# Reordering one step of a five-engine pipeline, and pairing the ninth taps of its convolution

### What is the reference?

```python
hidden = einsum('bchw,oc->bohw', gn(x), w_hidden)           # 64 -> 304 channels
hdw = conv3x3_depthwise(hidden, w_dw)
q, k, v, v_value = split(hdw, 4)                             # 76 channels each
qf, kf = rfft2(patch(q)), rfft2(patch(k))
vf = rd(rfft2(patch(v)) * fft_param)
qka = abs(rd(qf * kf));  v_a, v_p = abs(vf), angle(vf)
qf, kf = rd(qf), rd(kf);  qkp = angle(qf) - angle(kf)
out1 = layernorm(irfft2(v_a * exp(1j * qkp)))
out2 = layernorm(irfft2(qka * exp(1j * v_p)))
out3 = layernorm(irfft2(qka * exp(1j * qkp)))
x = x + einsum('bchw,oc->bohw', concat(v_value * out1, v_value * out2, v_value * out3), w_proj)
```

### What was edited?

VectorE's list in a step becomes rows, guard, products, deviations, residual, normalisation, spectra, variances. ScalarE squares the guarded spectra and the deviations ahead of evacuating the convolution, takes the logarithm of the norms after the second evacuation and the root after the fourth. GpSimd adds norms and logarithms ahead of multiplying the deviations. `n2` and `root` get two buffers. On TensorE two blocks of the convolution go together: four full-row matmuls for each, then the two ninth taps, one on rows 0 to 63 and one on rows 64 to 127 (its weights are laid on both halves). The four blocks use banks 0, 1, 4 and 0. The loads of a row of patches are issued one row earlier, ahead of the stores.

```diff
-        n2 = carve(NF2, 3 * SBN).rearrange("p (a n) -> p a n", a=3)
+        n2 = carve(NF2, 2 * 3 * SBN).rearrange("p (k a n) -> p k a n", k=2, a=3)
-        root = carve(NF2, SBN)
+        root = carve(NF2, 2 * SBN).rearrange("p (k n) -> p k n", k=2)
+        conv_bank = (0, 1, 4, 0)
...
+                def turn(i, k, more):
+                    if more:
+                        sp.wait_ge(yp_done, b * PROWS + i * 2 + (k + 1))
+                        load_rows(i * 2 + (k + 1))
+                    store_rows(i * 2 + (k - 2), k)
+                    sp.wait_ge(st_sems[k], b * 512 + i * 32)
+                    load_residual(i * 2 + k, k)
...
-                sp.wait_ge(yp_done, b * PROWS + 1)
-                load_rows(1)
-                with sp.Fori(1, PROWS // 2) as i:
+                for j in (1, 2):
+                    sp.wait_ge(yp_done, b * PROWS + j)
+                    load_rows(j)
+                with sp.Fori(1, PROWS // 2 - 1) as i:
                     for k in range(2):
-                        sp.wait_ge(yp_done, b * PROWS + i * 2 + k)
-                        load_rows(i * 2 + k)
-                        store_rows(i * 2 + (k - 2), k)
-                        sp.wait_ge(st_sems[k], b * 512 + i * 32)
-                        load_residual(i * 2 + k, k)
+                        turn(i, k, True)
+                for k in range(2):
+                    turn(PROWS // 2 - 1, k, k == 0)
...
-                def conv(n, t, row):
+                def conv(n, t, row, pair):
                     k = (t // SBROW) % 2
-                    if t % SBROW == 0:
+                    if t % SBROW == 0 and pair == 0:
                         pe.wait_ge(yp_done, b * PROWS + row + 1)
-                    for q in range(BLK):
-                        if 4 * t + q >= 2:
-                            pe.wait_ge(hdw_done, b * 4 * NSB + 4 * n + (q - 1))
-                        c0 = HW * (q // 2) + 32 * (t % SBROW) + 16 * (q % 2)
-                        o = psum[:, q % 2, 0:E4]
-                        def pixels(half, a, dx):
-                            return ynorm[0:64 * half, k, a, c0 + dx:c0 + dx + 16, :].rearrange("p w r -> p (w r)")
+                    def pixels(q, rows, a, dx):
+                        at = HW * (q // 2) + 32 * (t % SBROW) + 16 * (q % 2) + dx
+                        return ynorm[rows, k, a, at:at + 16, :].rearrange("p w r -> p (w r)")
+                    for h in range(2):
+                        q = 2 * pair + h
+                        o = psum[:, conv_bank[q], 0:E4]
+                        if q < 2 and t >= 1:
+                            pe.wait_ge(hdw_done, b * 4 * NSB + 4 * n - 2 * q)
+                        if q == 2 and t >= 1:
+                            pe.wait_ge(ft_done, b * USES + use(n - 1, t - 1, 5) + 1)
+                        if q == 3:
+                            pe.wait_ge(hdw_done, b * 4 * NSB + 4 * n + 1)
                         for dx in range(3):
-                            mm(o, pixels(2, 0, dx), WA[:, dx, :], start=(dx == 0), stop=False)
-                        mm(o, pixels(2, 1, 0), WB[:, 0, :], start=False, stop=False)
-                        mm(o, pixels(1, 1, 2), WB[0:64, 1, :], start=False, stop=True).then_inc(conv_done, 1)
+                            mm(o, pixels(q, slice(0, 128), 0, dx), WA[:, dx, :], start=(dx == 0), stop=False)
+                        mm(o, pixels(q, slice(0, 128), 1, 0), WB[:, 0, :], start=False, stop=False)
+                    for h in range(2):
+                        rows = slice(64 * h, 64 * h + 64)
+                        mm(psum[:, conv_bank[2 * pair + h], 0:E4], pixels(2 * pair + h, rows, 1, 2 - h), WB[rows, 1, :],
+                           start=False, stop=True).then_inc(conv_done, 1)
...
                     pe.wait_ge(ft_done, b * USES + tuse(m, s, 2) - 2)
+                    if s < NSB:
+                        pe.wait_ge(hdw_done, b * 4 * NSB + 4 * m + 3)
...
-                    if s < NSB:
-                        evacuate(m, s, 0)
+                        act.wait_ge(guard_qk, b * NSB + n + 1)
+                        fn(squares[:, 0:4, :], spec[:, k, 0:4, :], ACT.Square)
+                        act.wait_ge(guard_v, b * NSB + n + 1)
+                        fn(squares[:, 4:6, :], spec[:, k, 4:6, :], ACT.Square).then_inc(sq_done, 1)
                     if old:
...
-                    if s < NSB:
-                        evacuate(m, s, 1)
-                    if old:
                         for j in range(3):
                             act.wait_ge(dev_done, lbase + (j + 1))
...
                             fn(devsq[:, j], dev[:, (s - 3) % 2, j], ACT.Square).then_inc(dsq_done, 1)
                     if s < NSB:
+                        evacuate(m, s, 0)
+                        evacuate(m, s, 1)
+                    if new:
+                        act.wait_ge(n2_done, b * NSB + n + 1)
+                        fn(lnn[:, :, :], n2[:, k], ACT.Ln).then_inc(ln_done, 1)
+                    if s < NSB:
                         evacuate(m, s, 2)
+                        evacuate(m, s, 3)
                     if new:
-                        act.wait_ge(guard_qk, b * NSB + n + 1)
-                        fn(squares[:, 0:4, :], spec[:, k, 0:4, :], ACT.Square)
-                        act.wait_ge(guard_v, b * NSB + n + 1)
-                        fn(squares[:, 4:6, :], spec[:, k, 4:6, :], ACT.Square).then_inc(sq_done, 1)
-                    if s < NSB:
-                        evacuate(m, s, 3)
+                        act.wait_ge(lsum_done, b * NSB + n + 1)
+                        if t >= 2:
+                            act.wait_ge(ratio_done, b * NSB + n - 1)
+                        fn(root[:, k, :], lsum, ACT.Exp, scale=-0.5).then_inc(root_done, 1)
                     if s >= 4:
                         for c, rows in enumerate(rows3):
...
-                    if new:
-                        act.wait_ge(n2_done, b * NSB + n + 1)
-                        fn(lnn[:, :, :], n2[:, :, :], ACT.Ln).then_inc(ln_done, 1)
...
-                    if new:
-                        act.wait_ge(lsum_done, b * NSB + n + 1)
-                        if t >= 1:
-                            act.wait_ge(ratio_done, b * NSB + n)
-                        fn(root, lsum, ACT.Exp, scale=-0.5).then_inc(root_done, 1)
...
-                    if 3 <= s < NSB + 3:
-                        pool.wait_ge(dsq_done, b * 3 * NSB + 3 * m - 6)
-                        for j in range(3):
-                            last = tt(dev[:, (s - 3) % 2, j], dev[:, (s - 3) % 2, j], hdw[:, (s - 3) % 4, :, 3 * E:E4], ALU.mult)
-                        last.then_inc(vv_done, 1)
                     if 0 <= t < NSB:
                         pool.wait_ge(sq_done, b * NSB + n + 1)
-                        if t >= 1:
-                            pool.wait_ge(ratio_done, b * NSB + n)
+                        if t >= 2:
+                            pool.wait_ge(ratio_done, b * NSB + n - 1)
...
                         tt(lsum, lsum, lnn[:, 2, :], ALU.add).then_inc(lsum_done, 1)
+                    if 3 <= s < NSB + 3:
+                        pool.wait_ge(dsq_done, b * 3 * NSB + 3 * m - 6)
+                        for j in range(3):
+                            last = tt(dev[:, (s - 3) % 2, j], dev[:, (s - 3) % 2, j], hdw[:, (s - 3) % 4, :, 3 * E:E4], ALU.mult)
+                        last.then_inc(vv_done, 1)
...
-                    if s >= 5:
-                        residual1(m - 5, s - 5, (m - 5) // 8 + 1 if isinstance(m, int) else g + (s % LBODY >= 5))
-                    if 2 <= s < NSB + 2:
-                        spectra(m - 2, s - 2)
-                    if 3 <= s < NSB + 3:
-                        deviations(m - 3, s - 3)
-                    if 4 <= s < NSB + 4:
-                        normalised(m - 4, s - 4)
                     if 1 <= s < NSB + 1:
                         guard(m - 1, s - 1)
                         crossed(m - 1, s - 1)
+                    if 3 <= s < NSB + 3:
+                        deviations(m - 3, s - 3)
+                    if s >= 5:
+                        residual1(m - 5, s - 5, (m - 5) // 8 + 1 if isinstance(m, int) else g + (s % LBODY >= 5))
+                    if 4 <= s < NSB + 4:
+                        normalised(m - 4, s - 4)
+                    if 2 <= s < NSB + 2:
+                        spectra(m - 2, s - 2)
                     if 3 <= s < NSB + 3:
                         variances(m - 3, s - 3)
```

More of the change, by code:

```diff
@@ L640, in layer1 @@
                 def layer1(m, s, g):
+                    row = m // SBROW if isinstance(m, int) else g * 2 + (s % LBODY) // SBROW
                     if 3 <= s < NSB + 3:
@@ L643, in layer1 @@
                     if s < NSB:
-                        conv(m, s, m // SBROW if isinstance(m, int) else g * 2 + (s % LBODY) // SBROW)
+                        conv(m, s, row, 0)
+                        conv(m, s, row, 1)
                     if s >= 4:
@@ L764, in evacuate @@
```

(23 more changed lines are left out.)

### What did one profiled run look like?

How to read it: one execution, slowest core, us unless ns; L and a number is a source line. 1 busy time by engine, 2 the same in 40 slices (tenths; PEclk the granted TensorE clock), 3 DMA queues, 4 the chain that set the end, 5 groups by cost and what they waited for, 6 DMA issues and landing times.

```text
span 31270.7 us, 398411 instructions
## 1 busy us (share of the span) xinstructions
PE 27707.1 (89%) x108858; PEld 16166.8 (52%) x108858; DVE 25719.3 (82%) x38255; ACT 16897.8 (54%) x33368; POOL 12122.9 (39%) x8196
## 2 busy tenths in 40 slices
PE   7799987999879998799987999879998799987999
PEld 3455534555345554455544555445554455544555
DVE  7688876888778887788877888778887788877888
ACT  4455554555555555555554555545555555554555
POOL 1344413444134441344414444144441444414444
PEclk9899988999889998899988999989999899998999
DMA  1211112111121111211112111121111211112111
GB/s 25 67 37 37 34 23 67 36 37 34 25 69 37 35 32 24 69 37 37 31 24 69 37 37 31 24 69 37 37 31 23 70 36 37 33 22 70 37 37 31
DMA packets 1035091, 1236.21 MB, mean 40 GB/s; under 512 B 47658, under 2 KB 966806, under 8 KB 966934
## 3 DMA queue, kind: packets, MB, share of 16 engines
q1 hardware_dynamic: 1033623, 1222.66, 16.8%
HBM read 951.54 MB, written 270.86 MB: 39 GB/s over the span
## 4 chain that ended last, share of the span: by engine, by line
issue 45%; PE 27%; POOL 18%; ACT 4%; DMA 3%; SPq 1%; DVE 1%; ACTq 1%; POOLq 1%; DVEq 0%
PE psum L604 9%; POOL arena L880 5%; POOL arena L887 5%; PE psum L606 4%; POOL arena L897 3%; PE psum L605 3%; PE psum L614 3%; PE psum L586 2%; DMA x_scratch<-arena 2%; POOL arena L893 2%; PE psum L636 2%; PE psum L587 2%; ACT arena L813 2%; POOL arena L891 2%; POOL arena L848 2%
## 5 line engine op out<-in xcount | busy, mean ns | idle before, releaser
L880 POOL TENSOR_TENSOR arena<-arena 128x304 f32<-128x304 f32 x3072 | 4271.3, 1415 | 9865.8 <-ACT arena L795 9865.8
L604 PE MATMUL psum<-WA,arena 128*128 128x304 f32 x24576 | 7294.8, 433 | 194.6 <-DVE arena L1244 194.6
L765 ACT ACTIVATE arena<-psum 128x304 f32<-128x304 f32 x4096 | 1737.6, 424 | 8637.7 <-PE psum L606 8637.7
L604 PEld LDWEIGHTS psum<-WA,arena 128*128 128x128 f32 x24576 | 4421.3, 190 | 2683.7 <-issue 1469.2
L1058 DVE SCALAR_TENSOR_TENSOR arena<-arena,tap_w 128x512 f32<-128x512 f32 x4096 | 3094.7, 756 | 145.4
L606 PE MATMUL psum<-WB,arena 64*128 64x304 f32 x8192 | 3180.3, 468 | 0.0
L605 PE MATMUL psum<-WB,arena 128*128 128x304 f32 x8192 | 2767.6, 419 | 0.0
L614 PE MATMUL psum<-arena,FI 128*80 128x304 f32 x6144 | 2138.3, 430 | 609.1 <-ACT arena L819 609.1
L848 POOL TENSOR_TENSOR arena<-arena 128x512 f32<-128x512 f32 x512 | 652.5, 1274 | 5122.7 <-ACT arena L703 5122.7
L819 ACT ACTIVATE arena<-psum 80x304 f32<-80x304 f32 x6144 | 2342.0, 415 | 407.9 <-PE psum L614 218.2
L1149 DVE SCALAR_TENSOR_TENSOR arena<-arena 80x1216 f32<-80x1216 f32 (+1 forms) x2048 | 2480.0, 1251 | 41.4 <-ACT arena L776 41.4
(11 more groups left out here) (162 smaller groups left out, 51735.8 us busy)
## 6 DMA issues: line engine op xcount, KB each, us to landing
arena<-x_scratch SPq DMA_DIRECT2D x1024, 512.0 KB, 8.2
arena<-in_x SPq DMA_DIRECT2D x512, 512.0 KB, 6.8
x_scratch<-arena SPq DMA_DIRECT2D x256, 512.0 KB, 6.9
arena<-x_scratch SPq DMA_DIRECT2D x512, 256.0 KB, 4.0
out<-arena SPq DMA_DIRECT2D x512, 256.0 KB, 3.3
arena<-band_scratch SPq DMA_DIRECT2D x8, 1344.0 KB, 6.3
band_scratch<-arena SPq DMA_DIRECT2D x1, 1344.0 KB, 4.8
x_scratch<-padrow SPq DMA_DIRECT2D x16, 64.0 KB, 2.0
```

Source lines behind the costliest of these rows:

```text
L604: mm(o, pixels(2, 0, dx), WA[:, dx, :], start=(dx == 0), stop=False)
L880: last = tt(dev[:, (s - 3) % 2, j], dev[:, (s - 3) % 2, j], hdw[:, (s - 3) % 4, :, 3 * E:E4], ALU.mult)
```

### How fast was the old version?

| what | value |
|---|---|
| time, median of 3 runs | 31204.06 us (31194.2 to 31227.16) |
| profiled execution, its own time | 31272.32 us |
| span of the profile | 31270.7 us |
| mean granted TensorE clock | 0.952 of full speed |
| TensorE matmuls busy | 27707.1 us, 89% |
| VectorE busy | 25719.3 us, 82% |
| ScalarE busy | 16897.8 us, 54% |
| GpSimd busy | 12122.9 us, 39% |

### Faster or slower?

New time over old: 1.0766, so slower.

The changed kernel takes 33606.46 us (33577.2 to 33618.49) against 31214.0 us beside it: a ratio of 1.0766, 95% interval 1.0747 to 1.0784, or 2,392 us slower. The page of the changed kernel (after) begins so; the last line is a transfer queue that loads instructions, with packets, MB and share.

The account below looks back on a forecast made before the run. TensorE paces layer 1's 21.8 us steps; savings of 0.8, up to 0.5 and 0.5, less 0.5 back, leave some 20.5, with stalls 20.9. 0.9 us times 1,024 saves about 0.92 ms: 30,280 us, range 29,650 to 31,100.

Parts of the forecast that it names:

- the only loop that it summed: Layer 1, evacuation of transforms through threshold, guards, products, deviations and squares to evacuation 0 and the fourth quarter: 20.3 to 21.5 us.
- stall a little: TensorE, some 20.5 us of work alone, would wait slightly for the growing loop, giving 20.9 us a step.
- The way to slower that the prediction gave: The same loop, products slowed by GpSimd's norms to over 5 us, handovers late: step 22.3 us, 31,700 us; slower had chance 0.12.
- fewer trips into 64 rows: TensorE's convolution: two trips a step into the 64-row tap and back in place of four, 0.40 us each, 0.8 us less.
- overlap: TensorE's paired ninth taps on the two row halves, if they run together: up to 0.5 us more off a step.
- VectorE's 20 us: VectorE's work in a layer 1 step, about 20 us, said to leave it little slack.
- the row loads: Loads of rows of patches: said to matter little, as were the tables outside layer 1.

### Why was the prediction wrong?

It said 30,280 us, from a step of 20.9 us, and 0.82 for faster; the change made the kernel 7.7% slower, 33,606 us against 31,214. Three costs account for 2,309 of the 2,392 us, each taken away by a run: one after the other, TensorE's code gave 420, the spectrum buffer 1,257 and the evacuation 632 us.

**The main cause: the spectrum buffer.** VectorE's spectra went from the middle of the step to its end, and they read a buffer that ScalarE needs for the new transforms. With two buffers, evacuation waits for the spectra, TensorE's remaining transforms and then projection and inverse transforms wait for the evacuation, the products wait for the inverse transforms, and the spectra come after the products. This loop took 22.86 us a step at full clock, more than the 21.8 of the step before. In many steps TensorE's wait in it was followed by a stretch at half the clock (0.50 granted from 3002 to 3005 us, for example), and such a step took about 24.45 us. With four spectrum buffers alone the changed kernel took 32,343 us, 1,263 less. The prediction followed the buffers that the diff doubled (norms and roots), and never asked which buffer the moved spectra hold: the only loop that it summed ends at the evacuation of the convolution, and the way from the spectra back to the evacuation of the transforms has no term in it. That is the step that failed.

**The evacuation behind the squared deviations.** The prediction named this loop (guards, products, deviations, their squares, the first evacuation, the fourth block), estimated it at 20.3 to 21.5 us, a total without its terms, and let TensorE "stall a little". With the other two causes gone TensorE still waited 1.8 us a step on average for that evacuation, and most steps took 21.95 to 22.7 us; putting two evacuations ahead of the squares took the time from 31,929 to 31,297 us. The mechanism was right and its price, 632 us, larger. The way to slower that the prediction gave built on this loop, with products slowed to over 5 us, and reached 31,700 us; the loop through the spectrum buffer was the slower one. Nor were the products slowed: the three operations together fell from 4.8 to 3.9 us.

**TensorE's code.** The new waits lengthen its compiled eight-step loop from 1,542 to 1,558 instructions. From then on it loads its code again at each turn: two pauses of about 3 us, and half the clock behind them. In the changed kernel this cost 420 us (33,606 to 33,186 with three implied waits left out). On the kernel before it cost 1,071 us when idle waits made the loop longer and nothing else changed, and with the pairing of the taps alone the kernel took 32,685 us, 4.7% over its reference, by the same pauses and by more waits for ScalarE. The prediction counted no cost of instructions at all.

**Right, and too small:** the gain of the pairing on TensorE. The prediction took 0.8 us a step for fewer trips into 64 rows and up to 0.5 for overlap; two blocks went from 5.9 to 4.9 us, 2.0 us a step. The 0.5 was half of what the prediction's own rate gives: eight passes of a step become four, at 0.255 us each 1.0 us.

**Why nothing is gained even so.** With all three causes removed the kernel took 31,297 us, a ratio of 1.0027 (1.0017 to 1.0037), though TensorE has 2 us less to do in a step. VectorE is then busy 1,127.66 of 1,200 us, and its work in a step grew from 19.2 to 20.5 us (1,057.61 and 1,127.66 us in 55 steps each). The spectra, which now run beside GpSimd's sums and multiplies, grew most: three of their four two-input operations on 304 elements went from 0.46 or 0.47 us to 0.99 to 1.09. The prediction treated VectorE's 20 us as fixed. That GpSimd's work is what slows them was read from the timeline and not isolated by a run. One place in the changed kernel shows it well: of two operations of one shape, an addition and the subtraction behind it, the first took 2.28 us (3010.89) beside GpSimd's sum, which ended at 3012.84, and the second 0.46 us (3013.10). The Trainium skill, "SBUF — State Buffer", section "SBUF: two separate sides", says that a VectorE operation with two inputs in SBUF and a GpSimd operation that reads SBUF lock one shared pair of ports against each other, and that the one that starts later waits. The slower operations agree with it. The rest of the gain goes at ScalarE's pause of some 2.6 us in every eighth step, which the kernel before has too and hides: with VectorE nearly full it costs that step and the two behind it 5.8 us over the 21.2 us of the others. By these steps it is worth some 0.7 ms over the 1,024 steps, an estimate; no run took it away.

**No effect seen:** the row loads. VectorE's wait for them, 36.0 us in 1,200 before, is gone from the list of waits after. TensorE was busy 97% of that stretch before, so this wait can hardly have set the pace, but no run changed the loads alone.

### What carries over to other kernels?

When a consumer is moved later in an engine's list, list the buffers that it reads and who must write them next: double buffering that was ample before can close a loop through several engines, and here such a loop showed as a step in which no engine was full. Sum every loop that the new order closes, and not only the one that comes to mind first. Compare the instruction queues of the two pages: here a loop that grew by a few waits began to load its code at every turn. And when one engine gets time free, look at the next fullest one: what its work costs in the new place, and which short pauses of other engines it could hide before.

### What did the runs show of the hardware?

- With 1,542 instructions TensorE's loop ran from 2400 to 3600 us, in layer 1, without a single transfer on the instruction queue that grew; with 1,558 or 1,566 it loaded eight or nine packets of 16.4 KB at each turn (1,158 packets, 18.97 MB over the program, against 186 and 3.05 MB in the kernel before). The Trainium skill, "Runtime: NRT & Kernel Launch", section "Instruction fetch mechanics", gives TensorE room for 2,048 instructions, refilled in blocks of 16 KiB, and says that a taken branch out of the current window of two blocks must wait until its target is fetched. The size of the packets agrees, and so does the pause after the branch. But the loop that reloads is shorter than 2,048 instructions, and the one that does not is longer than two blocks; whether its length or its place among the blocks decides was not tried.
- Two ninth taps on different row halves, each of two fp32 passes, take 0.72 us together (from 3013.42 us after) and one alone 0.71 (from 3020.11 us before): here they overlap in full.
